# Attention and a mixture of experts on one core: routing in groups of tokens, each expert's rows in rooms of its own

### What does this kernel compute?

```python
x = hidden                                   # (1, 4096, 256) f32
x = x + attention(layernorm(x))              # 16 heads, softmax over 4096 keys; ends with out @ Wo.T + bo
xs = layernorm(x).reshape(4096, 256)
weights, sel = top_k(xs @ Wg, 2)             # 8 experts
weights = softmax(weights)
h = relu(einsum('td,edf->etf', xs, W1) + b1) # d_ff 1024
out_e = einsum('etf,efd->etd', h, W2) + b2
x = x + einsum('tk,tkd->td', weights, out_e[sel, tok])
```

### Which lines change?

Each expert gets 8 rooms of 512 rows of its own, and 8 more rooms serve unused blocks: 72 rooms, 36,864 rows. A row's place is the expert's base plus the token's rank, which needs only the tokens before it. The middle part becomes a pipeline over 8 groups of 4 tiles, in 10 steps: in step n group n is turned, projected and normalised, group n-1 is turned again, gated and its experts chosen, group n-2 is ranked, placed and scattered. TensorE adds the counts of earlier tiles by small matmuls with a matrix of ones, 11 a group. A row carries its token and the difference of the two logits; a second copy of three groups' rows (`b`) carries the difference with the other sign, so both choices are scattered group by group. In each block ScalarE takes the exponential of the differences, VectorE makes 1 / (1 + e), and ScalarE instead of VectorE multiplies the results. The last adds go out tile by tile rather than after all four tiles of a block. The rows are cleared in the attention loop, in 256 DMAs of 72 partitions x 2 rows x 1032 bytes, one in each unit of each chunk; the 23 DMAs are gone. The first block's weights are fetched once the totals of all groups are known.

```diff
-PAD = NT // 2
+EB = S // TB
+DX = D + 2
+ZR = 2
+NOBODY = 1.0e6
+LOGIT_MAX = 87.0
+ROOMS = E * EB + EB
+ZP = ROOMS * TB // (NT * 8 * ZR)
...
+        def sp_blank(sp, c, u):
+
+            sp.dma_start(xs_dram.rearrange("(n u p t) d -> n u p t d", n=NT, u=UNITS, t=ZR)[bass.ds(c, 1), u].rearrange("o p t d -> (o p) t d"),
+                         blank[0:ZP].unsqueeze(1).broadcast_to([ZP, ZR, DX])).then_inc(s["zero_out"], 16)
...
@@ -585,6 +598,7 @@
                             sp_m_in(sp, c + 1, 1 - par)
                     if u == 1:
                         sp_att(sp, c)
+                    sp_blank(sp, c, u)
                     if u == 2 and more:
                         sp_q(sp, c + 2, par, (slot4 + 2) % QR)
                     if u + 1 == UNITS and more:
...
-                sp.dma_start(xs_dram[b * TB:b * TB + TB].rearrange("(p t) d -> p (t d)", t=BT),
-                             fill[:, :, :].rearrange("p t d -> p (t d)")).then_inc(s["zero_out"], 16)
-            sp.wait_ge(s["dve_job"], before("dve", start["XT"]))
-            sp.dma_start(sum_dram[0:S].rearrange("(t p) d -> p t d", p=P), x1[:, :, :]).then_inc(s["added"], 16)
-            sp.dma_start(sum_dram[S:S + TB].rearrange("(p t) d -> p t d", t=BT), fill[:, :, 0:D]).then_inc(s["added"], 16)
-            sp.wait_ge(s["blk_made"], 1)
+            for q in range(4):
+                t = slice(8 * q, 8 * q + 8)
+                sp.wait_ge(s["x1_added"], 4 * q + 4)
+                sp.dma_start(sum_dram[0:S].rearrange("(t p) d -> p t d", p=P)[:, t, :], x1[:, t, :]).then_inc(s["sums_in"], 16)
+            sp.dma_start(sum_dram[S:S + TB].rearrange("(p t) d -> p t d", t=BT), x1[:, 0:BT, :]).then_inc(s["sums_in"], 16)
+            sp.wait_ge(s["blk_made"], 2)
             fetch_first(sp, 0)
             fetch_second(sp, 0)
-            sp.wait_ge(s["xs_out"], 16 * TOP * NT)
+            for k in range(BR):
+                sp.wait_ge(s[f"xs_out{k}"], 16 * TOP * GT * ((GROUPS + BR - 1 - k) // BR))
             for b in range(NBLK + 1):
                 if b < NBLK:
                     fetch_x(sp, b)
...
             for t in range(BT):
+                pool.wait_ge(s["y_done"], BT * b + t + 1)
                 nc.gpsimd.indirect_dma_start(
                     out=sum_dram, out_offset=bass.IndirectOffsetOnAxis(ap=row_token[:, b % 4, t:t + 1], axis=0),
                     in_=y[:, b % 2, t, :], in_offset=None, compute_op=ALU.add).then_inc(s[f"y_out{b % 2}"], 16)
...
                 nc.gpsimd.tensor_tensor(x1[:, t:t + 4, :], x1[:, t:t + 4, :],
                                         bob[:, :].unsqueeze(1).broadcast_to([P, 4, D]), ALU.add).then_inc(s["bias_added"], 1)
-            pool.wait_ge(s["pos_made"], 1)
-            pool.wait_ge(s["xn_done"], NT)
-            pool.wait_ge(s["zero_out"], 16 * NBLK)
-            pool.wait_ge(s["token_made"], 1)
-            for r in range(TOP):
-                pool.wait_ge(s["w_made"], r + 1)
-                for t in range(NT):
+            for t in range(NT):
+                if t % GT == 0:
+                    pool.wait_ge(s["xn_done"], t + GT)
+                    pool.wait_ge(s["pos_made"], t // GT + 1)
+                    pool.wait_ge(s["diff_made"], 2 * (t // GT + 1))
+                    pool.wait_ge(s["rows_twice"], t // GT + 1)
+                for r in range(TOP):
                     nc.gpsimd.indirect_dma_start(
                         out=xs_dram, out_offset=bass.IndirectOffsetOnAxis(ap=pos[:, r, t:t + 1], axis=0),
-                        in_=a_rows[:, t, :], in_offset=None).then_inc(s["xs_out"], 16)
-            pool.wait_ge(s["added"], 32)
+                        in_=b_rows[:, t % (BR * GT), :] if r else a_rows[:, t, :], in_offset=None).then_inc(s[f"xs_out{t // GT % BR}"], 16)
+            pool.wait_ge(s["sums_in"], 16 * 5)
             for b in range(NBLK):
                 if b + 1 < NBLK:
                     if b == 0:
...
+        def add_projection(dve, g):
+
+            dve.wait_ge(s["bias_added"], g + 1)
+            for j in range(2):
+                t = GT * g + 2 * j
+                dve.wait_ge(s["projected"], 2 * g + j + 1)
+                nc.vector.tensor_tensor(x1[:, t:t + 2, :], x1[:, t:t + 2, :], ps[:, 2 + j, :].rearrange("p (t d) -> p t d", t=2),
+                                        ALU.add).then_inc(s["x1_added"], 1)
...
+        def variances(dve, g, links):
+
+            tiles = range(GT * g, GT * g + GT)
+            for j in range(2):
+                dve.wait_ge(s["x1_added"], 2 * g + j + 1)
+                for t in tiles[2 * j:2 * j + 2]:
+                    links(nc.vector.bn_stats(stats[:, t], x1[:, t]), t == tiles[-1])
+            for t in tiles:
+                links(nc.vector.bn_aggr(mv[:, t], stats[:, t]), t == tiles[-1])
+            nc.vector.tensor_scalar(rstd[:, GT * g:GT * g + GT], mv[:, GT * g:GT * g + GT, 1], EPS, None,
+                                    ALU.add).then_inc(s["var_done"], 1)
...
+        def choose(dve, g, links):
+
+            tiles = slice(GT * g, GT * g + GT)
+            dve.wait_ge(s["gated"], g + 1)
+            nc.vector.tensor_copy(lg[:, tiles, :], ps[:, 6, 0:GT * E].rearrange("p (t e) -> p t e", e=E)).then_inc(s["lg_read"], 1)
...
-            for t in range(NT):
+            dve.wait_ge(s["top_done"], 2 * GT * g + GT)
...
-            dve.wait_ge(s["exp_done"], 1)
-            link(nc.vector.tensor_scalar(diff[:, :], e_diff[:, :], 1.0, None, ALU.add))
-            link(nc.vector.reciprocal(pw[:, 0], diff[:, :]))
-            link(nc.vector.tensor_tensor(pw[:, 1], e_diff[:, :], pw[:, 0], ALU.mult))
-
-            link(nc.vector.tensor_scalar(steps8[:, :], iota_f[:, 0:8], float(TB), None, ALU.mult))
-            link(nc.vector.tensor_tensor(below[:, :, :], iota_f[:, 0:E].unsqueeze(2).broadcast_to([P, E, E]),
-                                         iota_f[:, 0:E].unsqueeze(1).broadcast_to([P, E, E]), ALU.is_gt))
-
-            dve.wait_ge(s["ranks_done"], 1)
-            within = ps[:, 0, 0:NT * E].rearrange("p (t e) -> p t e", e=E)
-            totals = ps[:, 1, 0:NT * E].rearrange("p (t e) -> p t e", e=E)
...
+        def place(dve, g, links):
+
+            tiles = slice(GT * g, GT * g + GT)
+            dve.wait_ge(s["ranked"], g + 1)
+            nc.vector.tensor_tensor(slot[:, tiles, :], ps[:, 7, 0:GT * E].rearrange("p (t e) -> p t e", e=E),
+                                    base[:, :].unsqueeze(1).broadcast_to([P, GT, E]), ALU.add).then_inc(s["rank_read"], 1)
+            dve.wait_ge(s["rank_read"], g + 1)
             for r in range(TOP):
...
         def keep_rows(dve, b):
 
             dve.wait_ge(s[f"x_in{b % 2}"], 16 * (b // 2) + 16)
-            nc.vector.tensor_copy(row_w[:, b % 4], xb[:, b % 2, :, D]).then_inc(s["row_kept"], 1)
-            nc.vector.tensor_copy(row_token[:, b % 4],
-                                  xb[:, b % 2].rearrange("p t d -> p (t d)").bitcast(U32).rearrange("p (t d) -> p t d", t=BT)[:, :, D + 1]
-                                  ).then_inc(s["row_kept"], 1)
+            nc.vector.tensor_tensor(row_token[:, b % 4], xb[:, b % 2, :, D], spare[:, :], ALU.min).then_inc(s["row_kept"], 1)
+            nc.vector.tensor_scalar(row_logit[:, b % 4], xb[:, b % 2, :, D + 1], LOGIT_MAX, None, ALU.min).then_inc(s["row_kept"], 1)
+
+        def weigh_rows(dve, b):
+
+            dve.wait_ge(s["row_exp"], b + 1)
+            nc.vector.tensor_scalar(row_w[:, b % 4], row_w[:, b % 4], 1.0, None, ALU.add).then_inc(s["row_sum"], 1)
+            dve.wait_ge(s["row_sum"], b + 1)
+            nc.vector.reciprocal(row_w[:, b % 4], row_w[:, b % 4]).then_inc(s["w_made"], 1)
 
...
             dve.wait_ge(s["down_done"], d + 1)
             nc.vector.tensor_tensor(y[:, par, t], ps[:, 4 + d % 2, 0:D], b2b[:, b % 4], ALU.add).then_inc(s["y_sum"], 1)
-            dve.wait_ge(s["y_sum"], d + 1)
-            nc.vector.tensor_scalar(y[:, par, t], y[:, par, t], row_w[:, b % 4, t:t + 1], None, ALU.mult).then_inc(s["y_done"], 1)
...
-            choose(dve, link)
+
+            constants(dve, links)
+            for step in range(GROUPS + 2):
+                if step < GROUPS:
+                    add_projection(dve, step)
+                    variances(dve, step, links)
+                if 1 <= step <= GROUPS:
+                    choose(dve, step - 1, links)
+                if step < GROUPS:
+                    normalise(dve, step, links)
+                if step >= 2:
+                    place(dve, step - 2, links)
+            blocks(dve, links)
 
...
-            act.wait_ge(s["diff_made"], 1)
-            nc.scalar.activation(e_diff[:, :], diff[:, :], ACT.Exp).then_inc(s["exp_done"], 1)
+            for step in range(GROUPS + 1):
+                if step < GROUPS:
+                    for c in range(KC):
+                        act.wait_ge(s["a_turned"], 2 * step + c + 1)
+                        nc.scalar.copy(aT[:, c, step * TB:step * TB + TB], ps[:, c, :]).then_inc(s["aT_act"], 1)
```

(194 more changed lines are left out.)

170 lines of the change are left out of this document (54 added, 116 removed).

### What did one profiled run look like?

One profiled execution on the slowest core, in us unless ns is written; L12 is line 12 of the kernel. 1 busy time (PEld: TensorE's weight loads), 2 busy tenths in 40 slices (PEclk: granted clock), 3 DMA queues, 4 the chain that ended last, 5 costly groups with the idle time before them and its releaser, 6 DMA issues. The chain is left out here.

```text
span 4394.5 us, 244006 instructions
## 1 busy us (share of the span) xinstructions
PE 3633.6 (83%) x106896; PEld 2680.0 (61%) x106896; DVE 3662.6 (83%) x6386; ACT 3311.0 (75%) x3946; POOL 2063.9 (47%) x1846
## 2 busy tenths in 40 slices
PE   7538888888888888888888888888888877099997
PEld 4305666666666666666666666666666666067775
DVE  5289999999899999988999999999999823188885
ACT  2008999999899999988989999999999981044442
POOL 0014444455444445544444544455555541556665
PEclk8759999999999999999999999999999997599998
DMA  5412222222222222222222222222222226345554
GB/s 105 76 43 65 66 68 71 72 71 72 66 70 71 68 69 71 71 67 66 69 70 70 67 71 68 73 71 74 72 73 72 71 59 235 110 138 147 149 150 114
DMA packets 366867, 368.26 MB, mean 84 GB/s; under 512 B 108416, under 2 KB 342784, under 8 KB 361760
## 3 DMA queue, kind: packets, MB, share of 16 engines
q1 hardware_dynamic: 346432, 330.93, 27.8%
q0 software_dynamic: 16320, 20.52, 2.4%
q10 hardware_dynamic: 3040, 0.98, 0.1%
HBM read 95.48 MB, written 51.28 MB: 33 GB/s over the span
## 5 line engine op out<-in xcount | busy, mean ns | idle before, releaser
L717 DVE TENSOR_REDUCE b_mxp<-b_mx 128x1 f32<-128x512 f32 x4096 | 2647.7, 685 | 231.4 <-PE b_mx L834 194.8
L691 ACT ACTIVATE b_pr<-b_sc 128x1024 f32<-128x1024 f32 x2048 | 1980.2, 1019 | 343.1 <-PE b_sc L815 327.7
L857 PE MATMUL b_acc<-b_pr,vp 128*32 128x128 f32 x32768 | 1155.4, 276 | 38.3 <-issue 34.9
L857 PEld LDWEIGHTS b_acc<-b_pr,vp 128*32 128x32 f32 x32768 | 850.1, 110 | 308.4 <-issue 299.7
L803 PE MATMUL b_sc<-b_cm,b_rst 64*128 64x64 f16 x32768 | 808.1, 191 | 249.0 <-ACT b_pr L691 156.0
L834 PE MATMUL b_mx<-kst,b_qt 64*128 64x512 f16 x4096 | 819.4, 392 | 183.1 <-DVE b_mxp L717 161.9
L803 PEld LDWEIGHTS b_sc<-b_cm,b_rst 64*128 64x128 f16 x32768 | 670.2, 95 | 464.3 <-ACT b_pr L691 249.4
L614 POOL TENSOR_TENSOR b_ex<-b_ex 128x512 f32<-128x512 f32 x512 | 656.9, 1283 | 574.0 <-ACT b_ex L669 562.9
L624 POOL CAST b_rhi<-b_ex 128x512 f16<-128x512 f32 x512 | 316.2, 618 | 1082.8 <-ACT b_ex L678 778.8
L815 PE MATMUL b_sc<-b_qt,kst 64*128 64x64 f16 x32768 | 693.0, 191 | 65.4 <-issue 62.1
L815 PEld LDWEIGHTS b_sc<-b_qt,kst 64*128 64x128 f16 x32768 | 574.0, 95 | 89.1 <-issue 85.9
(11 more groups left out here) (148 smaller groups left out, 1778.2 us busy)
## 6 DMA issues: line engine op xcount, KB each, us to landing
b_rst<-b_rhi SPq DMA_DIRECT2D x1024, 128.0 KB
b_rst<-b_rlo SPq DMA_DIRECT2D x512, 128.0 KB
c_w1r<-in_L_ffn_W_dram SPq DMA_DIRECT2D x23, 1024.0 KB, 4.9
c_w2r<-in_L_ffn_W_dram SPq DMA_DIRECT2D x23, 1024.0 KB, 5.2
expert_tokens<-c_fill SPq DMA_DIRECT2D x23, 516.0 KB, 9.0
c_xb<-expert_tokens SPq DMA_DIRECT2D x23, 516.0 KB, 5.6
b_qt<-q_parts SPq DMA_DIRECT2D x64, 128.0 KB
attention_out<-b_att SPq DMA_DIRECT2D x34, 128.0 KB, 2.0
```

The lines of the kernel that those rows point to most:

```text
L691: nc.scalar.activation(pr[:, jt % 2, half, :], sc[:, half].rearrange("p a b -> p (a b)"), ACT.Exp).then_inc(s["p_ready"], 1)
L717: nc.vector.tensor_reduce(mxp[:, head, part:part + 1], mx[:, (bank + ab) % MX_RING, :], AX.X, ALU.max).then_inc(s["mx_used"], 1)
L857: ins = pe.matmul(acc[32 * (h % 4):32 * (h % 4) + 32, h // 4, :], vp[:, jt, VW * h:VW * h + 32], pr[:, jt % 2, h % 2].rearrange("p (a h i) ...
```

### How fast was the old version?

| what | value |
| --- | --- |
| time, median of 3 | 4387.36 us |
| the profiled execution: its time / its span | 4396.2 us / 4394.5 us |
| busy over the span: PE, DVE, ACT, POOL | 83%, 83%, 75%, 47% |
| attention loop, slices 3 to 32 of the page's 40: DVE and ACT mostly 80% or more, DMA engines mostly 20% | |
| 3640 to 3680 us: DVE busy 17.03 us, DMA at 381 GB/s | granted clock 0.77 |
| 3680 to 3720 us: PE busy 32.26 us, DVE 23.29 us | granted clock 0.78 |
| `expert_tokens<-c_fill`, the clearing, 23 DMAs of 516 KB | 9.0 us median to landing |
| `sums<-c_y,c_row_token`, 92 indirect adds | 5.8 us median to landing |
| `c_y` times the weight on DVE (L1233), 4 a block | in 3560 to 3900 us: 5 of them, 8.2 us |
| whole output copied from `sums` | 14.9 us |

### What did the forecast say?

The prediction took a series chain between attention loop and blocks, and TensorE in the blocks, as bounds. Gains of 37 us there and 4 at the end, less 4 for clearing, made 37 us: 4350 us, range 4330 to 4375.

### Did it help?

Run time stayed within half a per cent, down by 0.47%.

The changed kernel takes 4371.06 us (median of 5, 4363.52 to 4374.5), the kernel before, run beside it, 4389.3 us (4382.93 to 4395.19). The ratio is 0.9953 with a 95% interval of 0.9937 to 0.9969: 18 us faster by the medians, and inside the range, but half of the 37 us that were forecast.

What follows compares the result with a forecast made beforehand.

Steps and rivals of the forecast that it cites:

- the 37 us that were forecast: Whole kernel: 37 us from the middle part, plus 4 at the end, less 4 for clearing, a gain of 37 us.
- The scatter hidden behind a pipeline: Between attention loop and blocks: the scatter, about 82 us in series before, runs beside the rest; gain 37 us.
- 15 us for a group: Middle pipeline: period per group, from 14.5 us of TensorE's work with handovers in series with VectorE's.
- about 146 us from TensorE's start to the first read of rows: Middle part: eighth group placed about 133 us after the start, scatter and landing add 13 us; 182.6 us before.
- The ranks' 22 passes: Middle pipeline: a group's 11 rank matmuls, at 0.2 us a pass, take 4.5 us a group, 36 us in all.
- the feared 20 us period at 0.50: Middle pipeline: a clock of 0.50 would stretch the period to 20 us and leave almost no gain.
- Where the stretch before begins: Kernel before: TensorE starts at 3656.99 us and the first block's rows are read at 3839.61 us, 182.6 us later.
- The clearing in the loop: Attention loop: 256 clearing DMAs ride on DMA engines about a quarter busy; 4 us of delay allowed.
- Its strongest way to the other side: Attention loop: each clearing DMA in SP's queue holds the loop up by 0.2 us, 51 us in all, for 4401 us.
- The blocks: no gain, as forecast: Experts' blocks: bound by TensorE, 299.11 of 300 us, so moving the multiply gives nothing.
- The end: 4 us forecast: End of the kernel: adds that go out tile by tile hide three issues, a gain of 4 us.

### Why was the prediction right in direction and half out in size?

**The main cause of the measured outcome.** Between the attention loop and the experts' blocks the work now overlaps the scatter and starts with the first load, and that part shrank by 52.4 us in the traces (213.2 to 160.8 us). But the 256 clearing DMAs moved into the attention loop slow that loop by about 30 us: it grew from 3271.8 to 3300.1 us in the traces, and the clearing added alone to the kernel before, into a tensor that nothing reads, made that kernel 36 us slower (ratio 1.0094, interval 1.0077 to 1.0111). No run took the clearing out of the changed kernel's loop, so that it is all of the loss there is inferred from this addition. With 4 us lost in the blocks the net is 18 us by the medians, 4389.3 to 4371.06 us.

**The scatter hidden behind a pipeline: right, with two sizes inside a period off in opposite ways.** The prediction took 15 us for a group and about 146 us from TensorE's start to the first read of rows. The trace has 13.65 us for a group and 3813.7 - 3665.2 = 148.5 us. The cycle is the predicted one, TensorE's turning and projecting (1.97 and 4.97 us) in series with VectorE's add, statistics, choice and normalising. The prediction took 14.5 us of TensorE's work a group and half a us of waits. TensorE was busy for 67.5 of the 80 us from 3680 to 3760, which makes 11.5 us a group, and about 2 us a group were waits. The waits, for the normalised rows that it turns next, are this line's (3653 to 3820 us, busy us, mean ns | idle before):

```profile
L1445 PE MATMUL c_ps<-c_ident,c_a 128*128 128x128 f32 x64 | 15.8, 428 | 21.8 <-DVE c_a L1174 21.8
```

The ranks' 22 passes took 3.5 + 14.3 + 9.9 = 27.7 us over the eight groups, 3.5 us a group where 4.5 were expected; they lie beside VectorE's work but for the last group's, which took 0.47 + 2.52 + 1.72 = 4.7 us while the clock fell. The clock held at 0.74 to 0.75 from 3680 to 3760 us, so the feared 20 us period at 0.50 did not come.

**Where the stretch before begins: wrong, 18 us too little gained.** The prediction took 3656.99 us as TensorE's start before, from the chain of waits. The chain only follows what ended last; at 3656.99 us it picks up the last of four loads. TensorE had begun 18 us earlier, as the timeline of the kernel before shows:

```profile
3626.39 0.42 DVE L743 TENSOR_TENSOR b_att<-b_mx,b_rl 128x256 f32<-128x256 f32 x1
...
3639.03 3.65 PE L1400 MATMUL c_ps<-c_ident,c_a 128*128 128x128 f32 x16 [12.97 <-DMA c_a<-attention_out]
...
3644.93 3.40 PE L1400 MATMUL c_ps<-c_ident,c_a 128*128 128x128 f32 x16 [2.25 <-DMA c_a<-attention_out]
...
3656.99 2.58 PE L1400 MATMUL c_ps<-c_ident,c_a 128*128 128x128 f32 x16 [2.69 <-DMA c_a<-attention_out]
...
3660.29 2.04 PE L1405 MATMUL c_ps<-c_wo,c_aT 128*128 128x256 f32 x4 [0.72 <-ACT c_aT L1322]
```

The loads arrive one after another, and before, nothing was projected until the last had been turned: the first projection came 33.9 us after the last `b_att`. Now it comes 3667.8 - 3652.9 = 14.9 us after it, with one load there. With the changed kernel made to wait for all four loads, the middle part grew by 15 us (160.8 to 175.9 us) and the kernel's ratio to before went from 0.9953 (0.9937 to 0.9969) to 0.9989 (0.9972 to 1.0005). This gain was in no term of the sum.

**The clearing in the loop: the term that was mis-sized, 4 us taken, about 30 measured.** The prediction reasoned that the DMA engines were only a quarter busy. Their share did stay low (25.3% before and 29.2% after for the loop's queue, 500 to 3400 us), and yet the loop pays. Its strongest way to the other side named SP's queue, where each clearing stands ahead of the relation tiles' transfers. That is not the mechanism: with 8 bytes in place of 1032 in each transfer, the same 256 issues of 0.91 us cost only 6 us (2 to 12) in the kernel before, and with issues of 0.40 us but the full payload in the same number of transfers the kernel before lost 30 us (19 to 38). TensorE's waits for relation tiles did not grow by more than a few us either (`b_sc` for DMA `b_rst`: 12.8 us before, 13.8 us after).

What grew most is time in which TensorE waited for nothing that the profile shows. The waits of the kernel before, 500 to 3400 us (waited for: us in total, times, longest us):

```profile
PE b_sc L803 <- issue: 61.4, 107, 4.7
PE b_sc L815 <- issue: 55.4, 125, 1.1
PE b_acc L857 <- issue: 31.7, 60, 1.3
PE b_sc L803 <- DMA b_rst<-b_rhi: 12.8, 15, 1.5
PE b_mx L834 <- issue: 5.7, 16, 0.7
```

and after:

```profile
PE b_sc L821 <- issue: 73.9, 118, 4.2
...
PE b_sc L833 <- issue: 60.8, 138, 0.9
PE b_acc L875 <- issue: 31.5, 58, 1.8
PE b_sc L821 <- DMA b_rst<-b_rhi: 13.8, 15, 2.0
PE b_mx L852 <- issue: 7.2, 15, 0.7
```

The sum of the lines with "issue" is 154.2 us before and 173.4 us after; the waits for VectorE's maxima (`b_mxp`) grew from 62.1 to 70.4 us, those for ScalarE (`b_pr`) shrank from 126.0 to 121.9. But the sum goes with the length of a loop and not with the clearing in it. In the kernel before with the clearing added it was 137.0 us with 8 bytes a transfer (loop 3257.8 us), 152.7 with 72 transfers of 2064 bytes (3263.2), 165.6 with 144 transfers of 1032 (3285.9), and 177.4 with the same and no source read twice (3303.7). The trace of the kernel before without any clearing, at 154.2 us and a loop of 3271.8 us, stands in the midst of these, and the changed kernel with 72 transfers of 2064 bytes had no more than that, 154.1 us, in a loop of 3281.5 us. So these sums say where a longer loop loses time, and not what makes it longer.

Instructions themselves come by DMA here, in packets of about 16 KB, by this line of the changed kernel's page (packets, MB, share of the 16 engines' span); the kernel before has 857 packets:

```profile
q8 instruction: 858, 14.06, 1.4%
```

That TensorE's instructions arrive later when the clearing shares the DMA engines would be one way to such waits. It is a guess and not shown: from 500 to 3400 us the instructions' packets took 1.8% of the engines before and after, and no run moved the instructions or the clearing to other engines. How the clearing slows the loop stays open; that its payload does, and not its issues, is what the runs show. The Trainium skill (DMA: Bandwidth & Descriptors, Queues, rings and completion order) says that a DMA engine takes turns between its queues only at whole packets, each of several descriptors. By that rule a packet of one queue can hold up a packet of another even at a low mean load; no run here shows the turns themselves.

**The blocks: no gain, as forecast, and 4 us lost that weren't.** TensorE is the bound there, busy for 299.11 of 300 us before. After, it is busy for 294.44. Each block now starts about 0.17 us later relative to the last (22.31 us a block against 22.13, by the starts at 3867.22 and 4291.03 us, 19 blocks apart, after, and at 3936.74 and 4335.14 us, 18 apart, before), some 3.5 us in all. The timeline at the start of a block after:

```profile
3887.14 0.50 ACT L1349 ACTIVATE c_y<-c_y,c_row_w 128x256 f32<-128x256 f32 x1
3887.54 1.06 ACT L1357 CAST c_xT<-c_ps 128x512 f16<-128x512 f32 x2
3888.14 1.29 DVE L1272 TENSOR_TENSOR c_xT<-c_ps,c_xT 128x512 f16<-128x512 f32 x2 [2.98 <-ACT c_xT L1357]
...
3889.53 2.79 PE L1496 MATMUL c_ps<-c_xT,c_w1p 128*128 128x512 f16 x12 [0.40 <-issue]
```

and before:

```profile
3934.74 1.06 ACT L1311 CAST c_xT<-c_ps 128x512 f16<-128x512 f32 x2
3935.35 1.29 DVE L1209 TENSOR_TENSOR c_xT<-c_ps,c_xT 128x512 f16<-128x512 f32 x2 [1.85 <-ACT c_xT L1311]
...
3936.74 2.79 PE L1366 MATMUL c_ps<-c_xT,c_w1p 128*128 128x512 f16 x12
```

ScalarE's multiply of 0.50 us stands ahead of its cast of the next block's `c_xT`, VectorE's half of it ends as much later, and TensorE waits 0.40 us. This is read from the traces; no run put the multiply back on VectorE alone.

**The end: 4 us forecast, none found.** From the start of the last product of the first layer to the end of the span it is 4394.5 - 4353.4 = 41.1 us before and 4372.7 - 4331.4 = 41.3 us after. GpSimd's adds of the block before still stand in front of the last block's, and their landing is waited for, so the first adds of the last block can't start with their tile. Its four tiles were scaled from 4338.87 to 4345.91 us, and its first add was issued only at 4347.82, once the DMA of the block before had landed:

```profile
4347.82 1.55 POOL L1100 DMA_INDIRECT sums<-c_y,c_row_token  x1 [2.39 <-DMA sums<-c_y,c_row_token]
```

The misses have opposite signs. The middle gained 52 us where 37 were forecast (18 from the start, less 2.5 for a pipeline that took 148.5 us and not 146), the loop lost 28 in the traces where 4 were allowed, and blocks and end together lost 4 where 4 were to be gained. The range held because they partly cancel, not because each term was right.

### What carries over to other kernels?

A low mean share of DMA engines doesn't make extra transfers free for a loop that runs close to several engines' limits: move bytes into it only after a run that adds them alone, and clear no more than has to be cleared: with 8 bytes in place of 1032 in each transfer the cost fell from 36 us to 6. When phases become a pipeline, count the gain from the first arrival of each input, not from where the chain of waits picks up the last one. A small operation that moves from one engine to another's queue can delay what stands behind it there, even when that engine is half idle; here that is read from two traces (TensorE idle for 0.40 us a block after, not before).

### What did the runs show of the hardware beyond what was expected?

A DMA of 144 transfers of 1032 bytes took SP 0.91 us to issue when each source row was read twice and 0.40 us when every row was read once (medians of 256), with the same number of transfers. The two kernels were 36 us (34 to 49) and 30 us (19 to 38) over the kernel before, so the longer issue has no effect clear of noise. In the kernel before, 144 transfers of 8 bytes per piece cost 6 us over 256 pieces (ratio 1.0017, interval 1.0005 to 1.0028), 144 of 1032 bytes cost 30 to 36 us, and 72 of 2064 bytes 11 us by the medians and 9 to 26 us by the ratio (1.0040, interval 1.0020 to 1.0060), at the same DMA share as 144 of 1032 (29.1% against 29.3%). The kernel before itself had medians of 4378, 4389 and 4391 us in its three sets of runs, so differences under some 10 us mean something only as ratios on one chip.
